# An edge and expert layer on one core: a wider lead for the row makers, bias rows on VectorE, expert steps written out

### What is the reference?

```
xn = layernorm(x)
aggr[d] = sum over edges (s -> d) of xn[s] / max(number of edges into d, 1)
x = x + aggr @ W_l.T + xn @ W_r.T + b_r + mix(xn)      # mix: 8-head second-order linear attention
h = layernorm(x)
H = gelu(h @ W1 + b1)                                  # 625 x 1024
p = softmax(H @ Wg + bg);  e = argmax(p)               # one of 8 experts per node
out = x + p[e] * (H @ Wd[e] + bd[e])
```

### Which lines change?

In the edge phase:

- `groups_past(j)` names OHB + 2j and OHB + 2j + 1, one group further ahead.
- `act_steps` is 3 for every group: ScalarE makes 96 source rows, VectorE 64.
- ScalarE fills group 6 after all five `vz` copies.
- The flags: four compares on VectorE write bf16, TensorE sums them in five small matmuls after its first projection, VectorE does two compares, and GpSimd does the rest in fifteen instructions (on one partition, at most 160 elements).
- VectorE fills group 2 right after the flags' two compares, ahead of `head_sums(1)` and the last two bias adds.
- The v sums leave `sums`. A row of them is computed after `A_done` (five matmuls of 256 columns into bank 7), scaled by VectorE, and turned into two columns by two one-column products in the attention loop's third round.

In the expert phase:

- `selT`, its transposes, the products L1173 and the adds L836 are gone. The SP queue loads `bd` broadcast to 125 partitions (8 KB each) into the space of `v` and `z`, after `xs_ready` and ahead of the two loads of sorted rows. VectorE adds probability times bias row in each step.
- The products go to banks 4 to 7, and TensorE does not wait for the last gelu as a whole: the first four staged copies are made by VectorE in three parts (blocks 0 to 3, 4 to 6, 7), each part when its gelus are there. ScalarE copies for steps 4 to 11.
- All twelve steps are written out on all three engines.

```diff
 def act_steps(g):
-    return 5 if g == 0 else 4 if g % 3 == 1 else 3
+    return 3
 def groups_past(job):
-    return [g for g in (OHB + 2 * job - 1, OHB + 2 * job) if OHB <= g < NG]
+    return [g for g in (OHB + 2 * job, OHB + 2 * job + 1) if g < NG]
+FIRST_PARTS = ((0, KH // 2), (KH // 2, KH - 1), (KH - 1, KH))

 sync:
-    sp.dma_start(bd_sb[:, :], bd).then_inc(in_bd, 16)
     sp.wait_ge(A_ready, T + 1)
     for e in range(E): sp.dma_start(wd_sb[:, e, :, :], ...)
+    sp.wait_ge(xs_ready, 1)
+    sp.dma_start(bd_all, bd.partition_broadcast(TP)).then_inc(in_bd, 16)

 gpsimd:
+    pool.wait_ge(flag_read, 1)
+    step(nc.gpsimd.tensor_tensor(edge_tiles[:, :, 0:2], ..., ALU.add))
...
+    nc.gpsimd.tensor_copy(flags[:, :], two_code[:, :])
+    nc.gpsimd.tensor_copy(more[:, :, :], tile_of[:, :, :]).then_inc(flags_ready, 1)
-        pool.wait_ge(acc_ready, T + E + t)
+        pool.wait_ge(acc_ready, E + t)

 scalar:
-                if t == 2:
-                    fill(T + 1)
+            fill(T + 1)
-            with act.Fori(0, STEPS // EB) as i:
...
+            for n in range(EB, STEPS):
+                first = act.value_load(stair[0:1, 1, n:n + 1], max_val=(T - 1) * TP)
+                act.wait_ge(e_ps, n - EB + 1)
+                nc.scalar.copy(hT_step[:, n % EB, :, :], hT[:, :, bass.ds(first, TP)]).then_inc(hT_staged, 1)

 vector:
+            for k in range(1, T):
+                ins = nc.vector.tensor_scalar(ge[:, k - 1]..., dst_f[:, :], float(TP * k), None, ALU.is_ge)
+            nc.vector.tensor_scalar(edge_tiles[:, 0], past_first, GC * TP - 0.5, None, ALU.is_gt)
+            nc.vector.tensor_scalar(edge_tiles[:, 1], past_first, 0.5, None, ALU.is_gt).then_inc(flag_read, 1)
+            fill(2)
             head_sums(1)
...
+            dve.wait_ge(v_row_ps, 1)
+            nc.vector.tensor_scalar(v_row[:, :], ps[0:1, 7, 0:C], SC2 * SC2, None, ALU.mult).then_inc(v_row_read, 1)
...
+            firsts = [dve.value_load(stair[0:1, 1, n:n + 1], ...) for n in range(EB)]
+            for k0, k1 in FIRST_PARTS:
+                dve.wait_ge(h_ready, KH + k1)
+                for n, first in enumerate(firsts):
+                    nc.vector.tensor_copy(hT_step[:, n, k0:k1, :], hT[:, k0:k1, bass.ds(first, TP)]
+                                          ).then_inc(first_staged, 1)
             dve.wait_ge(rows_back, 32)
+            dve.wait_ge(in_bd, 16)
+            for n in range(STEPS):
...
+                if n:
+                    dve.wait_ge(acc_ready, n)
+                step(nc.vector.scalar_tensor_tensor(tile_x2, bd_all[:, bass.ds(at_bd, C)], tile_prob, tile_x2, ...))
+                dve.wait_ge(e_ps, n + 1)
+                nc.vector.scalar_tensor_tensor(tile_x2, ps[0:TP, 4 + n % EB, 0:C], tile_prob, tile_x2, ...
+                                               ).then_inc(acc_ready, 1)

 tensor:
-                for hg in range(2):
-                    for t in range(T):
-                        ins = mm(ps[:, 7, 2 * QB + hg:2 * QB + hg + 1], v[:, t, P * hg:P * (hg + 1)], ones_c[0:TP, 0:1], ...)
             ins.then_inc(A_done, 1)
+            pe.wait_ge(b7_free, JOBS)
+            for t in range(T):
+                ins = mm(ps[0:1, 7, 0:C], ones_c[0:TP, 0:1], v[:, t, :], start=(t == 0), stop=(t == T - 1))
+            ins.then_inc(v_row_ps, 1)
...
+            for n in range(STEPS):
+                e = pe.value_load(stair[0:1, 0, n:n + 1], max_val=E - 1)
+                if n >= EB:
+                    pe.wait_ge(hT_staged, n - EB + 1)
+                    pe.wait_ge(acc_ready, n - EB + 1)
+                for k in range(KH):
+                    if n < EB:
+                        for part, (k0, _) in enumerate(FIRST_PARTS):
+                            if k == k0:
+                                pe.wait_ge(first_staged, EB * part + n + 1)
+                    ins = mm(ps[0:TP, 4 + n % EB, 0:C], hT_step[:, n % EB, k, :], wd_sb[:, bass.ds(e, 1), k, :], ...)
+                ins.then_inc(e_ps, 1)
```

More of the change, by code:

```diff
@@ L44, in gps_layer @@
     EVEN = 112
-    assert (T + E - 1) % EB == 0 and EB <= T
+    assert EB <= T
     assert N == T * TP and NG * GC == NCH and H == 2 * HG
@@ L103, in gps_layer @@
         half_src = sb("half_src", [TP, NCH])
[L104 to L110, removed]
+        tile_of = sb("tile_of", [1, T, NG])
+        edge_tiles = sb("edge_tiles", [1, 2, T - 1, NG])
+        between = sb("between", [1, T, NG])
+        span = sb("span", [1, NG])
+        two_code = sb("two_code", [1, NG])
+        more_code = sb("more_code", [1, NG])
+        ones_col = sb("ones_col", [TP, 1], BF16)
         flags = sb("flags", [1, NG], I32)
@@ L829, in _ @@
             nc.vector.tensor_copy(stair[:, :, :], stair_f[:, :, :]).then_inc(stair_ready, 1)
+            dve.wait_ge(stair_ready, 1)
+            firsts = [dve.value_load(stair[0:1, 1, n:n + 1], max_val=(T - 1) * TP) for n in range(EB)]
+            for k0, k1 in FIRST_PARTS:
[3 more added lines that the diff above has]
+                                          ).then_inc(first_staged, 1)
@@ L886, in _ @@
                 projected(t, t, [(0, 2 * C, wqkv_sb[:, :, 0:2 * C])])
-                if t == 1:
+                if t == 0:
                     pe.wait_ge(flag_rows, 1)
-                    pe.wait_ge(ranks_ready, 1)
-                    mm(ps[0:1, 0, 0:T * NG], ones_c[0:TP, 0:1], in_tile[:, :, :].rearrange("p k g -> p (k g)"),
-                       start=True, stop=True).then_inc(flag_sum, 1)
+                    for j in range(GC):
+                        ins = mm(ps[0:1, 0, 0:(T - 1) * NG], ones_col[:, :], ge[:, :, :, j], start=(j == 0), stop=(j == GC - 1))
+                    ins.then_inc(flag_sum, 1)
             pe.wait_ge(in_wlr, 16)
@@ L1035, in _ @@
                     scores(u2 + 1)
+                if u2 == 2:
+                    pe.wait_ge(v_row_read, 1)
+                    for hg in range(2):
+                        ins = mm(ps[:, 7, C + hg:C + hg + 1], v_row[:, P * hg:P * (hg + 1)], ones_c[0:1, 0:1],
+                                 start=True, stop=True)
+                    ins.then_inc(v_sum_ps, 1)
                 values(u2)
@@ L1107, in hidden @@
                         gate(0)
-                    if again and k == KH - 1:
-                        pe.wait_ge(rows_back, 32)
-                        for t in range(T):
-                            ins = nc.tensor.transpose(wide(5)[0:E, t, :], selp[:, t, :], ident[0:TP, 0:TP])
-                        ins.then_inc(selT_ps, 1)
                     for lo, hi in SPLIT:
```

146 lines of the change are left out of this document (59 added, 87 removed).

### What does the profiler show before the change?

How to read it: one execution, slowest core, us unless ns; L and a number is a source line. 1 busy time by engine, 2 the same in 40 slices (tenths; PEclk the granted TensorE clock), 3 DMA queues, 4 the chain that set the end, 5 groups by cost and what they waited for, 6 DMA issues and landing times.

```text
span 284.5 us, 4770 instructions
## 1 busy us (share of the span) xinstructions
PE 246.6 (87%) x1465; PEld 151.8 (53%) x1466; DVE 140.4 (49%) x396; ACT 156.2 (55%) x231; POOL 21.4 (8%) x40
## 2 busy tenths in 40 slices
PE   8699599988888887688879997699799989999990
PEld 3348267554444443222228884354345558888880
DVE  3997995995698960973003647700540013111110
ACT  3899540999999997888883011432204336222100
POOL 7000000000000000500000000000071000000331
PEclk9999867999999999999999999889999999999998
DMA  4650000000000000059930000000024000000011
GB/s 133 250 182 0 3 2 2 2 3 5 2 2 2 2 2 5 0 189 427 417 152 2 1 0 0 2 0 0 0 56 120 13 0 2 1 0 0 18 36 36
DMA packets 5912, 14.76 MB, mean 52 GB/s; under 512 B 2727, under 2 KB 3794, under 8 KB 4734
## 3 DMA queue, kind: packets, MB, share of 16 engines
q1 hardware_dynamic: 4462, 12.41, 11.8%
q0 software_dynamic: 1280, 1.31, 1.7%
q10 hardware_dynamic: 144, 0.66, 0.6%
HBM read 13.07 MB, written 1.30 MB: 51 GB/s over the span
## 4 chain that ended last, share of the span: by engine, by line
PE 54%; ACT 31%; DVE 10%; issue 2%; DMA 1%; POOL 0%; DVEq 0%; ACTq 0%
ACT mem L458 21%; PE ps L1186 15%; PE ps L1116 11%; PE ps L1005 6%; ACT qk_sb L527 6%; PE ps L1071 4%; PE ps L916 4%; PE ps L1164 3%; PE ps L1062 2%; PE ps L1064 2%; PE ps L1081 2%; DMA edges_sb<-in_edges 1%; PE ps L1043 1%; DVE mem L626 1%; PE ps L1127 1%
## 5 line engine op out<-in xcount | busy, mean ns | idle before, releaser
L458 ACT ACTIVATE mem<-ids_m,half_src 125x628 bf16<-125x628 f16 x109 | 79.1, 817 | 7.5 <-PE ps L940 4.4
L916 PE MATMUL ps<-mem 125*128 125x501 bf16 x160 | 50.8, 400 | 9.9 <-issue 4.9
L626 DVE TENSOR_SCALAR mem<-node_ids,dst_f 125x628 bf16<-125x628 f16 x160 | 51.2, 377 | 0.0
L1186 PE MATMUL ps<-mem 128*125 x192 | 41.7, 380 | 0.2 <-DVE row L836 0.2
L1186 PEld LDWEIGHTS ps<-mem 128*125 128x125 f32 x192 | 35.9, 188 | 5.9 <-issue 0.6
L918 PE MATMUL ps<-mem 125*128 125x126 bf16 x160 | 36.5, 228 | 0.0
L916 PEld LDWEIGHTS ps<-mem 125*128 x160 | 16.6, 104 | 30.5 <-issue 19.2
L1116 PE MATMUL ps<-xnT,w_sb 128*128 128x512 f32 (+1 forms) x104 | 30.6, 454 | 1.9 <-ACT mem L558 1.9
L527 ACT ACTIVATE qk_sb<-ps,sc_col 125x626 f32<-125x626 f32 (+1 forms) x40 | 29.1, 779 | 5.5 <-PE ps L1005 5.5
L1116 PEld LDWEIGHTS ps<-xnT,w_sb 128*128 128x128 f32 x104 | 16.8, 200 | 15.6 <-issue 13.5
L849 DVE SCALAR_TENSOR_TENSOR row<-ps,row 125x256 f32 x12 | 5.8, 485 | 36.6 <-PE ps L1186 36.6
(11 more groups left out here) (198 smaller groups left out, 272.6 us busy)
## 6 DMA issues: line engine op xcount, KB each, us to landing
mem<-in_wd SPq DMA_DIRECT2D x8, 1024.0 KB, 13.2
w_sb<-in_w SPq DMA_DIRECT2D x1, 1024.0 KB, 8.8
wqkv_sb<-in_w_qkv SPq DMA_DIRECT2D x1, 768.0 KB, 4.2
x_all<-in_x ACTq DMA_DIRECT2D x1, 640.0 KB, 4.6
row<-rows_sorted SPq DMA_DIRECT2D x1, 579.7 KB
wlr_sb<-in_w_lr SPq DMA_DIRECT2D x1, 512.0 KB, 6.0
bqk_all<-in_b_qk SPq DMA_DIRECT2D x1, 256.0 KB, 5.1
wproj_sb<-in_w_proj SPq DMA_DIRECT2D x1, 256.0 KB, 6.6
```

What stands on the lines that cost most here:

```text
L458: ins = nc.scalar.activation(oh[:, g % OHB, 0, j, :], ids_m1[:, :], ACT.Sign, bias=half_src[:, g * GC + j:g * GC + j + 1])
L626: ins = nc.vector.tensor_scalar(oh[:, g % OHB, 1, j, :], node_ids[:, :], dst_f[:, col:col + 1], None, ALU.is_equal)
L916: mm(psf[:, bass.ds(first * BANK, TW + 1)], node_of, oh[:, buf, 0, j, 0:TW + 1], start=False, stop=False, skip_group_check=True)
L1186: ins = mm(ps[0:TP, b, 0:C], hT_step[:, b, k, :], wd_sb[:, bass.ds(e, 1), k, :], start=(k == 0), stop=(k == KH - 1))
```

### How fast was the old version?

| what | value |
|---|---|
| median of the runs | 286.92 us (286.75 to 287.32, 3 runs) |
| the profiled execution's own time | 286.28 us |
| its span in the profile | 284.5 us |
| mean granted TensorE clock | 0.972 |
| busy PE / DVE / ACT / POOL | 246.6 / 140.4 / 156.2 / 21.4 us |
| edge groups on TensorE | from 33.97 us to 113 us |
| expert products on TensorE | from 236.26 us to 277.98 us |

### What did the forecast say?

TensorE's instruction stream was taken to pace the edge groups at 2.2 us, and TensorE alone the expert phase. Terms summed to -10.6 us, rounded to -10.5: 286.92 to 276.4 us; own range 274.8 to 278, 8-in-10 range 273.5 to 280.

### Did it help?

The edit saved 3.6% of the run time.

The changed kernel takes 276.22 us (median of 4 runs, 274.62 to 277.89), the kernel before beside it 286.95 us: a ratio of 0.9635 (95% interval 0.9594 to 0.9677), 10.7 us less. The forecast was 276.4 us.

A forecast was written before the change was run, and what follows sets the result against it.

The forecast's parts named there:

- What paces the groups: Edge phase: TensorE's own instruction stream (flags word, address arithmetic, branch) sets 2.2 us a group; ScalarE's rows just keep ahead.
- (a): Start of edge phase: no rows between vz copies and projections 0.8 us earlier, so group 0 starts sooner: -2.8 us.
- (b): Edge phase, between groups 2 and 3: the v sums leave this stretch, the k sums stay: -2.1 us.
- (c): First three edge groups: TensorE's shorter idle time brings the full clock: -1.3 us, zero if the drop stays.
- (d): Edge phase: thirteen fewer ScalarE rows and one group more lead free only TensorE's few waits for rows: -0.4 us.
- (e): Flags on GpSimd: fifteen instructions of 0.4 us, ready at 24 us, hidden behind the vz copies: 0.
- rival 4: GpSimd's flag instructions run only when VectorE pauses, so group 0 starts at 46.5 us: +6 us, 293 us; chance 0.03.
- (f): v row after A_done: five products, 1.1 us, covered by the copies of A; two one-column products cost the total: +0.2 us.
- (g): Expert phase: transposes go, first product follows the last hidden block at once: -4.0 us; last add comes sooner: -0.2 us.
- (h): Bias transfer of 1000 KB, 8.8 us, issued after xs_ready ahead of the sorted-row loads, delays nothing: 0.

The follow-up runs named there:

- old-place run: Changed kernel with the v sums back behind the k sums, between groups 2 and 3: 279.18 us, ratio 0.9747 to the kernel before.
- rows-alone kernel: Kernel before with only the row makers changed: ScalarE makes 3 source rows in every group, both engines one group further ahead; 287.25 us, ratio 1.0004.
- one-part kernel: Changed kernel with the first four staged copies made whole behind the last gelu, not in three parts: 280.43 us, ratio 0.9742 to the kernel before.
- group 6's rows: Kernel before with only ScalarE's rows of group 6 moved behind the five vz copies: 285.27 us, ratio 0.9917.
- expert phase alone: Kernel before with only the expert phase of the change: 280.6 us, ratio 0.9774.
- the two with the v sums in the U jobs: Changed kernel with ten one-column v sum products in the first two U jobs between edge groups: 275.99 us; the same without the range check: 268.88 us.
- the old split: Changed kernel with source rows split as before, 109 by ScalarE and 51 by VectorE, longer lead kept: 277.07 us, ratio 0.9631 to the kernel before.
- the two without the check: Changed kernel without the flags word's range check: 267.74 us, ratio 0.9313; the same with the next group's word read ahead: 268.59 us, ratio 0.9345.

### Why was the prediction right, point by point?

**What paces the groups** was right and is shown, from both sides. Giving the row makers more room did nothing (1.0004), and taking two instructions out of TensorE's stream in each group gave 8.0 us, though the profile's chain had put 21% of the span on ScalarE's rows. The sign in the rows was the distance between a row being ready and its first use, and the 24 waits for "issue".

**(a)** was over by 0.8 us. The bank zeroing followed the copies as worked out, but "the projections themselves end about 0.8 us earlier" failed: the last vz copy starts at 29.98 us, and the last projection ended at about 29.95 us, where before it was 29.77. The product for the flags came early, but five small products took 0.81 us (L902), where before one took 0.4 and its wait 0.76; and the edge list landed 0.45 us later in this execution (4.62 us after its issue, not 4.17). The bound that I had named for projections not earlier, -2.1, is what came. In the changed kernel's second profile, with the edge list landed after 4.09 us, the last projection ends at 29.36 us and group 0 starts at 31.36 us: -2.6. So most of the miss is the landing in one execution, and of the estimated 0.8 us half came.

**(b), (c)** came as worked out: group 0 to group 3 took 3.4 us less. The old-place run gives 2.15 us for the v sums and leaves 1.3 for the clock.

**(d)** gave 0.9 us with the half clock at 46.8 us among it; by itself, as the rows-alone kernel shows, nothing measurable. What the 0.9 us are stays open: among the kernels with the old lead this stretch differs by 0.6 us between two profiles that have no half clock in it (67.8 and 67.2 us).

**(e)** GpSimd's flags took 8.4 us, 19.15 to 27.54, in place of 6 us; ready 3 us before they were wanted. That the two engines hold each other up, on which rival 4 was built, is real: the first of the fifteen lasted 2.21 us under seven rows of VectorE and 0.44 us without them, and in the other direction a VectorE instruction on 80 elements that took 0.19 us before, and 0.19 us with the rows of group 2 elsewhere, where GpSimd is done by then, took 0.39 us while GpSimd computed. From the timeline after:

```profile
26.50 0.52 POOL L447 TENSOR_TENSOR tile_of<-tile_of,between 1x160 f32<-1x160 f32 x1
...
26.69 0.39 DVE L686 TENSOR_SCALAR nrm<-nrm 125x80 f32<-125x80 f32 x1 [0.43 <-ACT nrm L518]
```

The Trainium skill, SBUF — State Buffer, section on who interferes with whom, says that of two such instructions the later one waits for the other's whole instruction. The trace agrees and is harsher: the wait went through seven instructions in a row, not only through the one in progress, as I had priced it at the end of rival 4. It stayed harmless because VectorE's other work there, sums and adds out of PSUM, let the other fourteen through: they took 6.1 us from the second on, with the rows of group 2 ahead of them or not.

**(f)** was mis-sized: +0.7 us, where I had +0.2. "Five products of 256 columns, 1.1 us" forgot that each f32 product is two instructions of 0.217 us, as I had counted them in the step's own row; it took 2.25 us (L1000), more than the copies of A hide. The two one-column products, to which I had given the 0.2 us, cost nothing. What I had not counted on the other side is that the v row fills TensorE's idle time ahead of the attention loop (last section).

**(g)** was right: -4.1 for -4.0, and -0.1 for -0.2 at the end. The parts carry 2.3 us of it, as the one-part kernel shows.

**(h)** was right: the bias transfer is issued at 177.45 us, and no wait for it stands ahead of the expert phase.

**Not in the sum** was the half clock at 183 us, 1.7 us in the profile before and absent in the one after, so that the profiled execution came out 1.2 us lower than its forecast while the median met it. It is not an effect of the change: it is back at 177 to 180 us in the profiles of four variants of the changed kernel, and the rows-alone kernel, with the old code there, has none.

**How much of the hit is luck.** The steps that the sum had come to -9.9 us in the two profiles, not -10.6: it had 0.8 too much for (a) and 0.5 too little for the cost of (f), and (d) made up 0.5. The medians are 10.7 us apart, and 11.6 in the later comparison. The clock can account for the rest, though not by an experiment. Beside the experiments 44 executions of the kernel before (one more took 417 us) had mean granted clocks of 0.962 to 0.980, 0.970 on average; the ten of the changed kernel have 0.992 on average. One stretch of 3.4 us at half clock lowers the mean of an execution by 0.006, so the changed kernel has some three such stretches fewer in an execution, and the sum counted only the 6.8 us at group 0. The mechanisms hold; that the median came within 0.2 us of the forecast is luck, all the more as the interval of the ratio is 2.4 us wide, where the prediction had counted on 0.6.

### What carries over to other kernels?

When the chain of waits names a producer, compare the time at which its output is ready with the time of its first use: if the gap is microseconds and the consumer's waits are "issue", the consumer's instruction stream is the bound, and register loads, range checks, address arithmetic and branches are what to remove. Put nothing between a copy and the zeroing or product that waits for it, however much lead the other work needs. After an idle gap of 2 us of TensorE, count the half clock that may follow as part of the gap's price, and compare executions by their mean granted clock before a difference of 1 to 2 us is put down to an edit.

### What did the runs show of the hardware?

The granted clock falls to 0.50 in stretches of 3.4 us or twice that. They came behind idle gaps of TensorE of 2.5 us (before, at 33 us) and 2.1 us (the one-part copies, at 230 us), and not behind 0.5 us (the changed kernel, at 31 us). The length of the gap alone does not decide. Ahead of the transposes at about 10 us the fourteen profiles have gaps of 1.7 to 3.6 us: all five of 2.9 us and more are followed by a half clock that begins at 10 to 12 us, and of the nine of up to 2.8 us only two (the ones of 2.0 and 2.7 us). Behind the gaps of 1.7 and 1.9 us ahead of `hidden(0)`, the same in all fourteen, nine have one, at 169 to 184 us.

The 1.45 us of idle time between A_done and the scores belong to both kinds. Of the seven profiles that have it (before, rows alone, group 6's rows, expert phase alone, old place, and the two with the v sums in the U jobs), five have a half clock that begins within 5 us of it; of the seven in which the v row fills it, none has. The executions agree: in the nineteen of the three variants of the changed kernel that have the idle time the mean clock never passed 0.991, while eight of the twenty-eight of the changed kernel, the old split and the two without the check reached 0.996 to 0.998. So the v row, which costs 0.7 us there, seems also to keep the clock up, and that may be why the kernels with shorter work there were no faster. These are counts, not a measured price; that TensorE's work in the gap is the cause was not tried by itself. A half clock of 3.4 us costs 1.7 us in the hidden blocks and expert products, 1.0 us in the attention loop (33.9 us for 32.9 with the rows alone), and about nothing among the edge groups.

The load of one word into a TensorE register (0.30 us) with its range check (0.15 and 0.02 us), in a chain of address arithmetic and a branch, made each group of 1.4 us of matmuls take 2.2 us; without the check 1.9 us.
